# Moving a scatter one step later in GpSimd's order in a mixture of experts

### Which function is being tuned?

```python
h = _ln(x, ln1_g, ln1_b).reshape(T, D)          # T = 1250, D = 512
probs = softmax(h @ Wr @ codebook.T / TEMP)     # 64 experts
vals, idx = jax.lax.top_k(probs, 2)
...
eh = silu(einsum('td,edf->tef', h, W1) + b1)    # DFF = 256
eo = einsum('tef,efd->ted', eh, W2) + b2
moe = einsum('te,ted->td', combine, eo)
shared = (silu(h @ Ws1 + bs1) @ Ws2 + bs2) * SHARED_SCALE
hmoe = moe + shared
```

### What was edited?

GpSimd's order in the loop over the pairs becomes gather(p + 2), scatter(p - 2) in place of gather(p + 2), scatter(p - 1). The scatter of pair 34 moves behind the loop; that of pair 35 stays where it was.

```diff
             for p in range(PAIRS0):
                 gp.wait_ge(tr_done, p + 1)
                 gather(p % 2, gat[:, p + 2:p + 3])
-                if p:
-                    gp.wait_ge(e_read, p)
-                    scatter((p - 1) % 2, lst[:, p - 1:p])
+                if p >= 2:
+                    gp.wait_ge(e_read, p - 1)
+                    scatter(p % 2, lst[:, p - 2:p - 1])
                 if 2 <= p < 2 + T:
                     t = p - 2
                     gp.wait_ge(xy_kept, T)
                     nc.gpsimd.tensor_tensor(XR[:, t, :], XR[:, t, :], row("bf2"), ALU.add).then_inc(bf2_added, 1)
+            gp.wait_ge(e_read, PAIRS0 - 1)
+            scatter(PAIRS0 % 2, lst[:, PAIRS0 - 2:PAIRS0 - 1])
             H = gp.value_load(last[0:1, 0:1], min_val=PAIRS0 // 2 - 1, max_val=NP // 2 - 1)
```

### What did one profiled run look like?

The page is one execution under the profiler, slowest core; times in us unless marked ns, Lnnn a source line. Parts: engine busy times, 40 slices in busy tenths (PEclk is TensorE's granted clock), DMA queues, the critical chain, the costliest instruction groups (busy, mean ns, idle before and its releaser), DMA issues.

```text
span 886.1 us, 11946 instructions
## 1 busy us (share of the span) xinstructions
PE 844.7 (95%) x3978; PEld 492.3 (56%) x3978; DVE 517.3 (58%) x1317; ACT 287.5 (32%) x560; POOL 153.1 (17%) x168
## 2 busy tenths in 40 slices
PE   3999999999989999999999999999999999999897
PEld 2565556655567444444456587456456545654464
DVE  7787677666776999999855584222223222222472
ACT  4531111200105666666334332223122212222283
POOL 6100002300100000000000211344422222222340
PEclk9999999999999999999999999999999999999999
DMA  9410000000327350510211524898898888895723
GB/s 274 166 49 1 1 1 1 1 0 1 136 96 173 84 117 1 116 49 1 68 62 46 181 106 163 276 314 317 302 320 318 321 315 289 320 317 209 201 54 94
DMA packets 41340, 129.81 MB, mean 146 GB/s; under 512 B 8393, under 2 KB 8835, under 8 KB 40639
## 3 DMA queue, kind: packets, MB, share of 16 engines
q1 hardware_dynamic: 32955, 110.76, 39.0%
q0 software_dynamic: 7872, 17.94, 5.6%
q10 hardware_dynamic: 452, 0.34, 0.2%
HBM read 118.48 MB, written 19.68 MB: 156 GB/s over the span
## 4 chain that ended last, share of the span: by engine, by line
PE 69%; DVE 12%; DMA 6%; issue 5%; DVEq 4%; ACT 2%; SPq 1%; POOL 1%; POOLq 0%; ACTq 0%
PE ps L1480 8%; DVE att L934 7%; PE ps L1739 7%; PE ps L1660 6%; PE ps L1757 6%; PE ps L1646 6%; DMA Zg<-z_d,gat 4%; PE ps L1458 4%; PE ps L1524 4%; PE ps L1611 4%; PE ps L1532 4%; PE ps L1441 3%; PE ps L1602 2%; PE ps L1575 2%; PE ps L1729 2%
## 5 line engine op out<-in xcount | busy, mean ns | idle before, releaser
L1085 DVE TENSOR_SCALAR hgT<-ps,cols 128x128 f32<-128x128 f32 x152 | 51.8, 403 | 152.1 <-PE ps L1729 142.1
L934 DVE TENSOR_TENSOR att<-es,C 125x832 f32<-125x832 f32 (+1 forms) x120 | 116.2, 1010 | 4.7 <-ACT es L1262 4.0
L1262 ACT ACTIVATE es<-ps 125x832 f32<-125x832 f32 (+1 forms) x120 | 95.4, 867 | 54.7 <-PE ps L1564 53.9
L1575 PE MATMUL ps<-att,V 125*64 125x416 f32 (+1 forms) x480 | 96.7, 525 | 5.5 <-DVE att L934 4.5
L1660 PE MATMUL ps<-Ws_s,hsT 128*125 128x512 f32 x160 | 75.0, 607 | 0.0
L1646 PE MATMUL ps<-hT,Ws_s 128*128 128x250 f32 x320 | 72.8, 379 | 0.4 <-issue 0.4
L1480 PE MATMUL ps<-mW,xnT 128*125 128x512 f32 x160 | 72.2, 594 | 0.0
L1739 PE MATMUL ps<-W,hgT 128*64 128x256 f32 x576 | 70.1, 385 | 0.4 <-DVE hgT L1085 0.4
L1646 PEld LDWEIGHTS ps<-hT,Ws_s 128*128 128x128 f32 x320 | 58.9, 189 | 19.4 <-issue 13.2
L1757 PE MATMUL ps<-W,ehT 128*64 128x512 f32 x288 | 68.0, 592 | 0.7 <-ACT ehT L1339 0.7
L608 POOL DMA_INDIRECT y_d<-eo,lst x35 | 35.6, 1018 | 177.2 <-ACT eo L1347 177.2
(11 more groups left out here) (249 smaller groups left out, 1204.1 us busy)
## 6 DMA issues: line engine op xcount, KB each, us to landing
W<-in_W SPq DMA_DIRECT2D x144, 512.0 KB
Kst<-qk_d SPq DMA_DIRECT2D x32, 156.2 KB, 5.6
Qst<-qk_d SPq DMA_DIRECT2D x32, 156.2 KB, 5.8
Yt<-y_d SPq DMA_DIRECT2D x10, 448.0 KB
Ws_s<-in_Ws SPq DMA_DIRECT2D x2, 2048.0 KB, 9.9
qk_d<-qk_hi POOLq DMA_DIRECT2D x4, 625.0 KB, 3.6
qk_d<-qk_lo POOLq DMA_DIRECT2D x4, 625.0 KB, 4.7
z_d<-yz POOLq DMA_DIRECT2D x10, 250.0 KB, 2.7
```

Source lines behind the costliest of these rows:

```text
L934: V_.tensor_tensor(att[:, n % AB, :, 0:w], es[:, n % EB, :, 0:w], C[:, s, o:o + w].unsqueeze(1).to_broadcast([P, 2, w]), ALU.mult).then_in ...
L1085: i = V_.tensor_scalar(hgT[:, u, k, :], bank(u, 128, 128, k * 128), col("g1", k), col("b1ln", k), ALU.mult, ALU.add)
L1262: S_.activation(es[:, n % EB, :, 0:w], scores_of(n, w), ACT.Exp, scale=float(DK) ** -0.5).then_inc(s_exp, 1)
L1575: k = MM(sums_of(i, 64 * j, 64, w), V[:, s, pair, j:j + 2, :], att[:, n % AB, j, 0:w], start=s == 0, stop=s == T - 1, skip_group_check=True)
```

### How long did it take before?

| what | value |
|---|---|
| time, median of 3 | 888.22 us |
| the profiled execution: time, span | 888.11 us, 886.1 us |
| busy over the span: PE, DVE, ACT, POOL | 95%, 58%, 32%, 17% |
| expert pairs, 550 to 818 us (268 us): PE, DVE, ACT, POOL busy | 263.29, 70.52, 62.90, 84.01 us |
| the same stretch: granted clock, DMA share, GB/s | 1.00, 0.85, 301 |
| the same stretch: GpSimd before its scatters, waiting for ScalarE's copy | 177.2 us in 35 waits |
| the same stretch: SyncE before the second weights, waiting for the result matmul | 184.2 us in 34 waits |

### What was expected?

The prediction took TensorE to bound the expert pairs, with waits for gathered rows as most of the rest. It summed 888.2 - 4.6 (row waits) + 0.3 (delayed weights) = 883.9 us, range 882.2 to 887.0 us.

### Did it help?

Change in run time: -0.46%.

| | kernel before | kernel after |
|---|---|---|
| time, median of 13 runs | 888.22 us (885.59 to 891.57) | 883.96 us (881.56 to 887.13) |
| ratio, 95% interval | 1 | 0.9954 (0.9941 to 0.9967) |
| the profiled execution: time, span | 888.11 us, 886.1 us | 884.99 us, 883.2 us |
| first to last hidden matmul of the 36 pairs | 265.21 us | 260.45 us |

What follows compares the result with a forecast made beforehand.

Steps and rivals of the forecast that it cites:

- What bounds the stage: Expert pairs, 550 to 818 us: TensorE bounds, busy 263.29 of 268 us; most of the rest is five row waits, 3.7 us.
- The mechanism: GpSimd's pair loop: gather stands behind a scatter awaiting ScalarE's copy; the change issues it some 6 us sooner, ending all five waits.
- The sum: Whole kernel: 888.2 us, less 4.6 us of row waits, plus 0.3 us for delayed weights, gives 883.9 us.
- The first term: Expert pairs: 3.7 us of recorded row waits, scaled as 1.24 to 1.0, save 4.6 us of stage time.
- The second term: Expert pairs: weight transfers pushed aside by earlier gathers take 0.3 us off the gain.
- The milder rival: Expert pairs: weights become late in place of rows, time near 886 us; no own chance, within 0.3% given 0.20.
- The strongest way to the other side: Result buffers free later, ScalarE's copy delays result matmuls 0.1 us in 36 pairs, row waits stay: 891.8 us; slower given 0.06.

### Why was the prediction right, and the two terms that were off?

**What bounds the stage.** It said that TensorE sets the pace of the expert pairs and that what is left beside its work are waits for gathered rows. That held. Without lateness the 36 pairs take 259.2 us in the traces of before and after alike (265.21 - 6.01 and 260.45 - 1.25 us).

**The mechanism.** It said that the gather of a pair goes out late because GpSimd stands before a scatter that waits for ScalarE's copy, and that the change lets it go some 6 us sooner. This is the main cause of the measured 4.3 us: GpSimd stood before the scatter, the rows of some pairs came late to TensorE, and now none does. The median time from a gather's issue to the transposes that read its rows grew from 7.6 to 12.9 us, and TensorE's waits for rows in the pairs fell from 3.7 us in five to none. Two runs show that the moment is enough. With the scatter put directly ahead of the gather again but free of its wait, so that the gather still went out early, the kernel took 884.7 us, with no wait for rows, against 884.0 us for the changed kernel beside it. With the new order kept but each gather held 2 us longer than in the kernel before, it took 890.84 us against 888.8 us for the kernel before, with six waits for rows. What the prediction left out is that the change also takes the scatter's bytes from ahead of the gather in their common queue. With the new order and the gather held to 0.2 us behind its moment in the kernel before, the kernel took 886.76 us against 890.65 us (ratio 0.9943), with two recorded waits for rows. So at that moment the scatter's place may have brought the gain as well. By the traces it is the smaller effect, some 0.3 to 0.4 us in a gather's median time to landing, and the earlier gather makes it needless; how the two would share the 4.3 us was not settled.

**The sum: two terms were off and offset each other.** The first term scaled the 3.7 us of recorded matmul waits by the one pair that was looked at (1.24 us lost for 1.0 us recorded) to 4.6 us. The lateness (the time from a pair's hidden transposes to the next hidden matmul beyond the 0.80 us of an undisturbed pair, added up) is 6.0 us in the trace of before, and 5.3 us in a second trace. What a late gather costs beyond the recorded wait is a nearly constant 0.27 us (0.75 us lost for 0.48 recorded, 0.90 for 0.63, 1.24 for 0.97), so a ratio from the longest wait undersizes the short ones. A sixth late pair, 0.60 us, has its wait for rows only in the weight loads, and smaller delays add 0.4 us. The second term, 0.3 us for weights pushed aside, was too small as well: 1.25 us of lateness is left in the trace of after, 1.6 and 0.5 us in two more. The net of the first traces, 6.0 - 1.25 = 4.8 us, lies beside the predicted 4.6 - 0.3 = 4.3 us and the measured 4.3 us. By the means of all traces, two of before and three of after, the net is 4.5 us. The middle of the forecast was therefore hit better than its terms deserved; that is luck.

**The milder rival**, weights late in place of rows at some 886 us, came about in part: about a fifth of what the rows had cost came back as weights. Between 560 and 760 us the stage moves 318 GB/s before and 322 GB/s after, with a DMA share of 0.90 in both; with the rows early, the transfers that still came late were weights.

**The strongest way to the other side**, result buffers freed later so that ScalarE's copies hold TensorE back, did not come: all 36 of ScalarE's copies wait for TensorE, none for a scatter. The scatter keeps its moment, as the prediction said (it still leaves 1.38 us after the copy begins), and the stretch from the last pair's hidden matmul to the end is unchanged at 76.3 us.

**What was not foreseen** lay outside the change: in the first profile of after the granted clock fell in part of 490 to 538 us (0.91 and 0.94 in its two stretches, 1.00 in the profile of before), and the first pair began 1.85 us later. In a second profile of before it fell there too (0.88, and the first pair 3.5 us later than in the first). The first profile of each kernel alone would have shown a gain of 3.1 us.

### What carries over to other kernels?

When one engine issues both the loads of later work and the stores of earlier work in program order, look at what each of its issues waits for: a load that needs only a free buffer should not stand behind a store that needs a result. Keep the store's own condition as it is and move only its place; here that cost nothing, since the store left at the same moment. To size the gain, add up the delay of the next dependent instruction pair by pair, not the recorded waits, and look which transfer comes next when the late one is mended.

### What did the runs show of the hardware?

Here a gather that was issued later did not land as much later. With 2 us added ahead of every gather the median time from issue to landing was 5.0 us (scatter ahead) and 4.6 us (scatter behind), where it was 6.7 and 6.8 us in two traces of the kernel before, and the lateness stayed at 5.5 to 5.9 us in place of growing by up to 2 us in each of 36 pairs. Why the flight shortens was not tested; that a gather ends with the traffic that it shares the DMA engines with (DMA share 0.9) is a guess. The row of a gather on GpSimd lasts 1.03 us, its landing takes up to 8.24 us. The Trainium skill, "Perfetto Trace Analysis", section "DMA Instruction — SWDGE (GPSIMD)", says that such a row ends when the descriptors have been written and not when the data has moved; this trace agrees. By the fit in the Trainium skill, "DMA: Bandwidth & Descriptors", section "Anatomy of one DMA — SWDGE (gpsimd) path", a 256 KB transfer would take an estimated 2.0 + 0.6 = 2.6 us; the late gathers on which the end of the kernel hung took 5.3 to 8.2 us beside the weights, two to three times that, so the measurement decides.

The pair near 650 to 661 us was disturbed in nearly every trace, whatever the order: by 1.24 and 0.77 us for rows in the two traces of before, by 1.0 us for weights in the second and 0.42 us in the third trace of after, by 1.03 us for weights with the early gather behind a scatter; only the first trace of after shows nothing there. What slows the transfers there was not looked for.
